# One swap in VectorE's queue: the middle job's low part ahead of the pass over the scores, in one step per head

## The chip, the cores and the metric

The kernel runs on the 8 cores of one Trainium2 chip. Each core has a matrix engine (TensorE), VectorE, ScalarE, GpSimd and SyncE, each with its own queue of instructions that it works through in order, and each waits for the others by semaphores. All eight cores run the same program on different rows. The metric is the time of one execution in microseconds on the slowest core.

## What is computed

Four blocks follow each other on a residual `x` of shape (4, 1024, 256): a resampler (cross attention with layer norms), a mixture of 64 experts, a second attention, and a feed-forward block with quantization and a convolution. The change lies in the first, the resampler. Its reference, cut to what matters:

```
xn = _layernorm(x, gamma_media, beta_media)
ln = _layernorm(latents, gamma_lat, beta_lat)
q = ln @ Wq + bq
kv_input = jnp.concatenate([xn, ln], axis=1)
kv = kv_input @ Wkv + bkv
k, v = jnp.split(kv, 2, axis=-1)
q, k, v = (to_heads(q), to_heads(k), to_heads(v))      # 8 heads of 128
q = q * DH ** (-0.5)
sim = jnp.einsum('bhid,bhjd->bhij', q, k)
attn = jax.nn.softmax(sim, axis=-1)
out = jnp.einsum('bhij,bhjd->bhid', attn, v)
out = out.transpose(0, 2, 1, 3).reshape(b, -1, INNER)
return out @ Wo + bo
```

Each of 1024 latents attends to 1178 rows (154 of the context and the 1024 latents themselves). Two cores share a batch, 512 latent rows each.

## The kernel before, in words

Products are made in float32 accuracy by splitting each operand: a high part (a rounded copy, `...h`) and a low part (the rest, `...l`), and three matmuls (high with high, high with low, low with high). The high part is made by ScalarE from a PSUM bank, the low part by VectorE, from the same bank, after it. Only then is the bank free.

The resampler (`resample_stage`) runs 32 steps `w`: 8 heads of 4 tiles of 128 latents. In a step TensorE makes the scores of tile `w`; it turns (transposes) the probabilities of tile `w - 2` in three groups, two ahead of the scores and one after; every other step it multiplies a pair of turned tiles with the values and projects the result of an earlier pair. VectorE makes the pass over the scores (`p`, L646): it copies the 1182 score columns from PSUM, scaled, with their row-wise extreme. ScalarE then takes the exponential (L495).

Between these stand the jobs: keys, queries and values of the next heads, written as a table `MAKES` by hand, up to four in a step. `jobs_of(w)` cuts them in three: `begin` (the first), `middle` (the second) and `end` (the rest). On TensorE the begin job stands ahead of the turns, the middle job behind the scores, the end jobs behind the third turned group. On ScalarE the order is begin high part, two groups, middle high part, third group, exponential, end high parts. On VectorE it is begin low part, the first two groups' low parts (`low(x, 0)` and `low(x, 1)`, L591), the pass over the scores, middle low part (L581 for values, L585 for keys and queries), `low(x, 2)` (L591, L597), end low parts.

The first 18 jobs take turns in two banks. All later ones share one bank (`bank_of`), so TensorE waits for the low part of the job before:

```
before = [j for j in range(m) if bank_of(j) == bank_of(m)]
if before:
    pe.wait_ge(job_lo, before[-1] + 1)
```

In the heads 1 to 6 (of 0 to 7) the third step (w = 6, 10, 14, 18, 22, 26) has three jobs: the next head's query at the begin, one block of values in the middle and one at the end. The following step begins with another value block. Every other step from the second head on has no end job. The names in the rows: `x_ps` are the PSUM banks, `x_vh` and `x_vl` the values' parts, `x_pth` and `x_ptl` those of the turned probabilities, `x_wvh`, `x_kvh` and so on the weights and the normed rows.

Of the kernel before, what the change touches and what calls it, by code (L numbers as in the profile page):

```python
# [30 lines left out]
TILES = OWN // P  # L31
# [33 lines left out]
def moments(own, dve, S, tiles):  # L65
    for t in tiles:
        own.step(dve.bn_stats(S.st[:, t, :], S.xres[:, t, :]))
    own.wait()
    for t in tiles:
        own.step(dve.bn_aggr(S.mv[:, t, :], S.st[:, t, :]))  # L70
# [50 lines left out]
def resample_stage(nc, A, S):  # L121
# [12 lines left out]
    with ExitStack() as ctx:  # L134
# [117 lines left out]
        def bank_of(m):  # L252

            second = 0 if m < len(ENTRY) else YB if m < EARLY else JOB
            return second if m % 2 else JOB

        def jobs_of(w):

            js = [ORDER.index(j) for j in MAKES[w]] if w < STEPS else []
            return js[0:1], js[1:2], js[2:]  # L260

        def behind(w, lag, period):

            at = w - lag
            return at // period if at >= 0 and at % period == 0 and at < STEPS else None

        def out_unit(w):

            return UNITS - 2 + w - STEPS - 1 if w > STEPS else behind(w, O_LAG, 2)

        def add_unit(w):

            return UNITS - 3 + w - STEPS if w >= STEPS else behind(w, Y_LAG, 2)
# [14 lines left out]
        def width(u):  # L288
            return PTW[u % 2]

        def job_out(m):

            kind, i, c = ORDER[m]
            b = ps[:, bank_of(m), :]
            if kind == "k":
                s = slice(c * SN, (c + 1) * SN)
                return b[:, 0:SN], kh[:, i % 2, s], kl[:, i % 2, s], S.col("bk")[:, i:i + 1]
            return b[:, 0:OWN], qh[:, i % 2, :], ql[:, i % 2, :], S.col("bq")[:, i:i + 1]
# [210 lines left out]
        def _(dve):  # L509
# [64 lines left out]
            def job(m):  # L574
                kind, i, c = ORDER[m]
                dve.wait_ge(job_hi, m + 1)
                if kind == "v":
                    s = 2 * (i % 2)
                    r = slice(0, P) if c < R_FULL else slice(2 * R_SET, 3 * R_SET)
                    dst = (vl if c < R_FULL else vh)[r, s:s + 2, c, :]  # L580
                    dve.tensor_tensor(dst, ps[r, bank_of(m), 0:PAIR].rearrange("p (s d) -> p s d", d=P), vh[r, s:s + 2, c, :].bitcast(F32),  # L581
                                      ALU.subtract).then_inc(job_lo, 1)
                else:
                    src, h, l, bias = job_out(m)
                    dve.scalar_tensor_tensor(l, src, bias, h.bitcast(F32), ALU.add, ALU.subtract).then_inc(job_lo, 1)  # L585

            def low(x, g):
                lo, hi = GRP[g]
                dve.wait_ge(hi_done, 3 * x + g + 1)
                mid = min(hi, R_FULL)  # L590
                last = dve.tensor_tensor(turn_dst(ptl, x, lo, mid), turn_src(x, g)[:, 0:mid - lo, :],  # L591
                                         turn_dst(pth, x, lo, mid).bitcast(F32), ALU.subtract)
                if hi > mid:

                    r = slice(R_SET, 2 * R_SET)
                    dst = turn_dst(pth, x, mid, hi)[r, :, :]
                    last = dve.tensor_tensor(dst, turn_src(x, g)[r, mid - lo:hi - lo, :], dst.bitcast(F32), ALU.subtract)  # L597
                last.then_inc(lo_done, 1)
# [15 lines left out]
            def out_low(u):  # L614
                dve.wait_ge(o_high, u + 1)
                dve.tensor_tensor(ol[:, 0:width(u)], ps[:, PV, 0:width(u)], oh[:, 0:width(u)].bitcast(F32), ALU.subtract).then_inc(o_split, 1)

            def halo_part(n):

                got = ps[:, PV, HY:HY + 2 * KT].rearrange("p (k c) -> p k c", c=2)[:, :, 0]  # L620
                dve.wait_ge(y_done, UPH * (n + 1))
                if n == 0:
                    dve.tensor_copy(yh[:, :], got).then_inc(yh_added, 1)
                else:
                    dve.wait_ge(yh_added, n)
                    dve.tensor_tensor(yh[:, :], yh[:, :], got, ALU.add).then_inc(yh_added, 1)  # L626

            for w in range(END):
                begin, middle, end = jobs_of(w)
                for m in begin:  # L630
                    job(m)
                u, x = out_unit(w), behind(w, TURN_LAG, 1)
                if u is not None and w <= STEPS:
                    out_low(u)
                if x is not None:
                    low(x, 0)
                    low(x, 1)
                if u is not None and w > STEPS:
                    out_low(u)
                if w < STEPS:  # L640
                    dve.wait_ge(s_done, w + 1)
                    if w == 1:
                        dve.wait_ge(ha_done, 1)
                    if w >= NP:
                        dve.wait_ge(turned, 3 * (w - NP + 1))
                    dve.tensor_scalar(p[:, w % NP, 0:3 * SN].rearrange("p (b c) -> p b c", c=SN), scores, -R_SCALE, R_BIG, ALU.mult, ALU.min,  # L646
                                      accum_out=nmx[:, w % 2:w % 2 + 1]).then_inc(s_read, 1)
                if w == 0:
                    dve.wait_ge(ha_hi, 1)
                    dve.tensor_tensor(hal[:, :], ps[:, HA, 0:KT * R_HEADS], hah[:, :].bitcast(F32), ALU.subtract).then_inc(ha_made, 1)  # L650
                for m in middle:
                    job(m)
                if u is not None and u % UPH == UPH - 1:
                    halo_part(u // UPH)
                if x is not None:
                    low(x, 2)
                for m in end:
                    job(m)
                if w == 1:
                    dve.wait_ge(hs_done, 1)  # L660
                    dve.tensor_scalar(ph[:, 0:3 * SN].rearrange("p (b c) -> p b c", c=SN), h_scores, -R_SCALE, R_BIG, ALU.mult, ALU.min,  # L661
                                      accum_out=hmx[:, :]).then_inc(hs_read, 1)
                if w == 2:
                    dve.wait_ge(h_exp, 1)
                    own.link(dve.reciprocal(hsum[:, :], hsum[:, :]))
                    dve.tensor_scalar(ph[:, DUP:DUP + R_KV], ph[:, DUP:DUP + R_KV], hsum[:, :], None, ALU.mult).then_inc(h_normed, 1)
                if w == 3:
                    dve.wait_ge(h_hi, 1)
                    n = R_FULL * R_HEADS
                    dve.tensor_tensor(hpl[:, :, :], ps[:, PV, 0:n].rearrange("p (c n) -> p c n", n=R_HEADS), hph[:, 0:R_FULL, :].bitcast(F32),  # L670
                                      ALU.subtract)
                    r = slice(R_SET, 2 * R_SET)
                    dve.tensor_tensor(hph[r, R_FULL, :], ps[r, PV, n:n + R_HEADS], hph[r, R_FULL, :].bitcast(F32), ALU.subtract).then_inc(h_lo, 1)
                if w == 5:
                    dve.wait_ge(bo_done, 1)
                    own.link(dve.tensor_tensor(tbo[:, :], ps[:, YB, 0:DIM], S.rows[:, ROW_BO0:ROW_BO0 + DIM], ALU.add))
                    dve.wait_ge(tanhed, 1)
                    dve.tensor_scalar(tbo[:, :], tbo[:, :], tg, None, ALU.mult).then_inc(tbo_made, 1)
                    dve.wait_ge(tbo_made, 1)
                    own.step(dve.tensor_tensor(xres[:, 0:TILES, :], xres[:, 0:TILES, :],  # L680
                                               tbo[:, :].unsqueeze(1).broadcast_to([P, TILES, DIM]), ALU.add))
                    own.link(dve.tensor_tensor(xres[0:1, TILES, :], xres[0:1, TILES, :], tbo[0:1, :], ALU.add))
                u = add_unit(w)
                if u is not None:
                    y_part(u)
                if u == UNITS - 2:

                    dve.wait_ge(y_added, UNITS - 1)
                    moments(own, dve, S, range(TILES // 2))
# [1544 lines left out]
```

## Time and profile before

| what | us |
|---|---|
| median of 3 runs | 552.06 |
| lowest and highest of them | 550.98, 552.97 |
| the profiled execution | 552.93 |
| its span on the slowest core (core 0) | 550.9 |
| spans of all cores | 542.5 to 550.9 |

The profile shows one execution on the slowest core. A row of the timeline gives a start and a duration in microseconds; instructions of one engine overlap a little at their ends (a matmul is reported longer than the distance to the next one), so distances are taken from start to start. The resampler's steps lie between 44 and 284 us of the span.

### The profile page before, as it was taken

Reading aid. Unit: us, or ns where it says so; the run is one execution under the profiler, and the core shown is the slowest. Engines: PE = TensorE matmul, PEld = TensorE weight load, DVE = VectorE, ACT = ScalarE, POOL = GpSimd, SP = SyncE. Lnnn points to the kernel's source line nnn. Section 1 sums busy time; section 2 is a strip of 40 time slices with the busy share of each in tenths; the row PEclk is TensorE's granted clock in tenths of the full one; section 3 lists DMA queues with packets and bytes.
Section 4 is the critical chain, followed back from the end, with each engine's and each line's share of the span. In section 5 each row is a group of like instructions: output and inputs, shape, how many; then the busy total and the mean of one; then the engine's idle time right before and its main releaser. Section 6 shows DMA issues by size and latency. Waiting matters only on the chain. (4 is left out here: it accounts for less than half of the span.)

```text
span 550.9 us, 8883 instructions; the slowest of 8 cores (542.5 to 550.9 us)
## 1 busy us (share of the span) xinstructions
PE 461.1 (84%) x3325; PEld 430.5 (78%) x3325; DVE 342.2 (62%) x741; ACT 285.6 (52%) x563; POOL 133.3 (24%) x235
## 2 busy tenths in 40 slices
PE   0499899999999999999984989999999589963724
PEld 0398689999999999999973889999999468742712
DVE  2823486667766676667856734445655757757766
ACT  1322464545555555555614865556688357724742
POOL 0401112131022202010103665537942020000002
PEclk9998999999999999999995999999999879996756
DMA  7600032101010100000006225995551000000001
GB/s 184 201 1 0 1 125 78 30 1 48 1 30 1 30 1 11 1 10 3 1 1 236 77 87 182 222 279 155 160 178 53 2 0 2 1 1 0 1 1 38
DMA packets 13777, 33.51 MB, mean 61 GB/s; under 512 B 1805, under 2 KB 5863, under 8 KB 12071
## 3 DMA queue, kind: packets, MB, share of 16 engines
q1 hardware_dynamic: 12704, 30.93, 18.7%
q10 hardware_dynamic: 1031, 2.02, 1.3%
q8 instruction: 27, 0.44, 0.3%
q14 instruction: 15, 0.12, 0.1%
HBM read 32.28 MB, written 0.66 MB: 60 GB/s over the span
## 5 line engine op out<-in xcount | busy, mean ns | idle before, releaser
L465 ACT ACTIVATE x_pth<-x_ps 128x512 fp32r<-128x512 f32 (+1 forms) x96 | 47.0, 526 | 17.9 <-PE x_ps L742 17.4
L405 POOL COPY x_p<-x_p 128x26 f32<-128x26 f32 x64 | 11.2, 207 | 185.0 <-ACT x_p L495 185.0
L591 DVE TENSOR_TENSOR x_ptl<-x_ps,x_pth 128x512 fp32r<-128x512 f32 (+1 forms) x96 | 50.1, 549 | 8.9 <-ACT x_pth L465 8.8
L1209 PE MATMUL moe_ps<-moe_xh,moe_wh 128*128 128x258 f32 x160 | 46.8, 292 | 4.8 <-DVE moe_gl L1169 3.4
L1169 DVE TENSOR_TENSOR moe_gl<-moe_ps,moe_gh 128x514 fp32r<-128x514 f32 x40 | 27.6, 692 | 34.9 <-ACT moe_gh L1092 34.9
L742 PE MATMUL x_ps<-all_ident,x_p 128*128 128x128 f32 x320 | 45.9, 274 | 1.9 <-DVE all_wraw L661 1.1
L646 DVE TENSOR_SCALAR_CACHE_REDUCE x_p<-x_ps 128x1182 f32<-128x1182 f32 x32 | 44.3, 1384 | 3.0 <-PE x_ps L754 2.1
L1209 PE MATMUL moe_ps<-moe_xh,moe_wl 128*128 128x258 f32 x160 | 45.7, 285 | 0.0
L1209 PE MATMUL moe_ps<-moe_xl,moe_wh 128*128 128x258 f32 x160 | 45.7, 285 | 0.0
L1225 PE MATMUL moe_ps<-moe_gl,moe_wh 128*128 128x256 f32 (+1 forms) x160 | 45.3, 283 | 0.0
L1225 PE MATMUL moe_ps<-moe_gh,moe_wh 128*128 128x256 f32 (+1 forms) x160 | 45.2, 283 | 0.0
L1225 PE MATMUL moe_ps<-moe_gh,moe_wl 128*128 128x256 f32 (+1 forms) x160 | 45.3, 283 | 0.0
L495 ACT ACTIVATE x_p<-x_p,x_nmx 128x1178 f32<-128x1178 f32 x32 | 40.9, 1278 | 4.7 <-DVE x_p L646 3.8
L775 PE MATMUL x_ps<-x_pth,x_vh 128*128 128x256 f32 (+1 forms) x144 | 42.5, 295 | 0.6 <-DVE x_yh L626 0.4
L775 PE MATMUL x_ps<-x_pth,x_vl 128*128 128x256 f32 (+1 forms) x144 | 40.6, 282 | 0.0
L775 PE MATMUL x_ps<-x_ptl,x_vh 128*128 128x256 f32 (+1 forms) x144 | 40.5, 281 | 0.0
L742 PEld LDWEIGHTS x_ps<-all_ident,x_p 128*128 128x128 f32 x320 | 37.0, 141 | 4.0 <-issue 1.6
L1083 ACT ACTIVATE moe_ps<-moe_ps,all_cols 128x514 f32<-128x514 f32 x40 | 26.4, 660 | 23.7 <-PE moe_ps L1209 23.7
L456 ACT ACTIVATE x_vh<-x_ps 128x256 fp32r<-128x256 f32 (+1 forms) x40 | 15.2, 382 | 43.4 <-PE x_ps L728 43.4
L1167 DVE TENSOR_TENSOR moe_ps<-moe_ps,moe_gate 128x514 f32<-128x514 f32 x32 | 22.4, 701 | 24.1 <-ACT moe_ps L1083 16.3
L754 PE MATMUL x_ps<-x_kh,x_qh 128*128 128x394 f32 x96 | 35.7, 372 | 0.5 <-DVE x_ql L585 0.5
L1209 PEld LDWEIGHTS moe_ps<-moe_xh,moe_wh 128*128 128x128 f32 x160 | 30.8, 193 | 6.0 <-issue 5.9
(390 smaller groups left out, 1442.3 us busy)
## 6 DMA issues: line engine op xcount, KB each, us to landing
moe_gate<-moe_cw_rows SPq DMA_DIRECT2D x64, 128.5 KB, 4.9
all_wraw<-in_wmoe SPq DMA_DIRECT2D x5, 1024.0 KB, 5.4
moe_raw<-in_wmoe SPq DMA_DIRECT2D x5, 1024.0 KB, 6.3
x_early<-in_wf SPq DMA_DIRECT2D x1, 2048.0 KB, 12.2
x_raw_kq<-in_wkq SPq DMA_DIRECT2D x7, 256.0 KB, 4.0
x_early<-in_xc SPq DMA_DIRECT2D x1, 1562.0 KB, 9.6
x_raw_v<-in_wv SPq DMA_DIRECT2D x4, 256.0 KB, 5.4
x_p<-in_wkT SPq DMA_DIRECT2D x1, 1024.0 KB, 15.1
```

The lines of the kernel that those rows point to most:

```text
L465: act.activation(turn_dst(pth, x, lo, hi), turn_src(x, g), ACT.Copy).then_inc(hi_done, 1)
L495: act.activation(row, row, ACT.Exp, bias=nmx[:, w % 2:w % 2 + 1], scale=-1.0, accum_out=sums[:, w % (2 * TILES):w % (2 * TILES) + 1]).then ...
L591: last = dve.tensor_tensor(turn_dst(ptl, x, lo, mid), turn_src(x, g)[:, 0:mid - lo, :], turn_dst(pth, x, lo, mid).bitcast(F32), ALU.subtract)
L646: dve.tensor_scalar(p[:, w % NP, 0:3 * SN].rearrange("p (b c) -> p b c", c=SN), scores, -R_SCALE, R_BIG, ALU.mult, ALU.min, accum_out=nmx[ ...
L742: last = pe.transpose(ps[:, TURN + (x + g) % 2, (n - lo) * P:(n - lo + 1) * P], p[:, x % NP, DUP + n * P:DUP + (n + 1) * P], ident[:, :])
L754: last = pe.matmul(scores[:, c, :], q[:, n % 2, t * P:(t + 1) * P], k[:, n % 2, c * SN:(c + 1) * SN], start=(i == 0), stop=(i == 2))
L775: pe.matmul(out, v[:, s, c, :], x[u % 2][:, c, :], start=(c == 0 and i == 0), stop=False)
L1083: act.activation(hid(u), hid(u), ACT.Silu, bias=bias).then_inc(silu_done, 1)
L1167: dve.tensor_tensor(hid(u), hid(u), halves(gate[:, q % NG, :]), ALU.mult).then_inc(gate_done, 1)
L1169: dve.tensor_tensor(halves(gl[:, u % 2, :]), hid(u), halves(gh[:, u % 2, :]).bitcast(F32), ALU.subtract).then_inc(g_split, 1)
L1209: last = pe.matmul(out, w[:, s, cut], x[:, k, cols], start=(i == 0), stop=(i == 3 * KT - 1))
L1225: last = pe.matmul(out_bank(d, half), w[:, s, cut], x[:, u % 2, out_cols(half)], start=False, stop=(u == BLOCKS - 1 and i == 2 and (half = ...
```

## The change

In the steps after the first head that have an end job, VectorE makes the middle job's low part ahead of its pass over the scores, instead of behind it.

```diff
+                first = w >= TILES and bool(end)
+                for m in middle if first else ():
+                    job(m)
                 if w < STEPS:
                     dve.wait_ge(s_done, w + 1)
...
-                for m in middle:
+                for m in () if first else middle:
                     job(m)
```

The condition holds in six steps. VectorE's queue in step 6, before (`x0_ql` is the begin job's low part, `x0_ol` the low part of an earlier attention output, `x0_ptl0` the low parts of turned groups, `x0_p` the scores' copy):

```order
83 L585 SCALAR_TENSOR_TENSOR x0_ql<-x0_ps,all_cols,x0_qh 128x512 [waits x0_job_hi,x0_dve_own]
84 L616 TENSOR_TENSOR x0_ol<-x0_ps,x0_oh 128x256 [waits x0_o_high]
85 L591 TENSOR_TENSOR x0_ptl0<-x0_ps,x0_pth0 128x4x128 [waits x0_hi_done] x2
86 L646 TENSOR_SCALAR x0_p,x0_nmx<-x0_ps 128x1182 [waits x0_turned,x0_s_done]
87 L581 TENSOR_TENSOR x0_vl<-x0_ps,x0_vh 128x2x128 [waits x0_job_hi]
```

and now:

```order
83 L585 SCALAR_TENSOR_TENSOR x0_ql<-x0_ps,all_cols,x0_qh 128x512 [waits x0_job_hi,x0_dve_own]
84 L616 TENSOR_TENSOR x0_ol<-x0_ps,x0_oh 128x256 [waits x0_o_high]
85 L591 TENSOR_TENSOR x0_ptl0<-x0_ps,x0_pth0 128x4x128 [waits x0_hi_done] x2
86 L581 TENSOR_TENSOR x0_vl<-x0_ps,x0_vh 128x2x128 [waits x0_job_hi]
87 L649 TENSOR_SCALAR x0_p,x0_nmx<-x0_ps 128x1182 [waits x0_turned,x0_s_done]
```

The last two rows have changed places, and the wait for the middle job's high part now stands ahead of the pass. The same in step 14, with the rest of the step and the begin of the next (the two `x0_vl` in one row are step 14's end job and step 15's begin job), before:

```order
155 L591 TENSOR_TENSOR x0_ptl0<-x0_ps,x0_pth0 128x4x128 [waits x0_hi_done] x2
156 L646 TENSOR_SCALAR x0_p,x0_nmx<-x0_ps 128x1182 [waits x0_turned,x0_s_done]
157 L581 TENSOR_TENSOR x0_vl<-x0_ps,x0_vh 128x2x128 [waits x0_job_hi]
158 L591 TENSOR_TENSOR x0_ptl0<-x0_ps,x0_pth0 128x128 [waits x0_hi_done]
159 L597 TENSOR_TENSOR x0_pth0<-x0_ps,x0_pth0 32x128
160 L581 TENSOR_TENSOR x0_vl<-x0_ps,x0_vh 128x2x128 [waits x0_job_hi] x2
```

and now:

```order
155 L591 TENSOR_TENSOR x0_ptl0<-x0_ps,x0_pth0 128x4x128 [waits x0_hi_done] x2
156 L581 TENSOR_TENSOR x0_vl<-x0_ps,x0_vh 128x2x128 [waits x0_job_hi]
157 L649 TENSOR_SCALAR x0_p,x0_nmx<-x0_ps 128x1182 [waits x0_turned,x0_s_done]
158 L591 TENSOR_TENSOR x0_ptl0<-x0_ps,x0_pth0 128x128 [waits x0_hi_done]
159 L597 TENSOR_TENSOR x0_pth0<-x0_ps,x0_pth0 32x128
160 L581 TENSOR_TENSOR x0_vl<-x0_ps,x0_vh 128x2x128 [waits x0_job_hi] x2
```

The third group's low part and the end job's low part keep their places behind both. ScalarE's queue in a changed step stands before and now as follows (row 104 is the middle job's high part, 106 the exponential, 107 the end job's high part and the next begin job's):

```order
104 L456 ACTIVATE x0_vh<-x0_ps 128x2x128 [waits x0_job_done]
105 L465 ACTIVATE x0_pth0<-x0_ps 128x2x128 [waits x0_turned]
106 L495 ACTIVATE x0_p,x0_sums<-x0_p,x0_nmx 128x1178 [waits x0_s_read]
107 L456 ACTIVATE x0_vh<-x0_ps 128x2x128 [waits x0_job_done] x2
108 L465 ACTIVATE x0_pth0<-x0_ps 128x4x128 [waits x0_turned] x2
```

Nothing moves there; the exponential waits for the pass (`x0_s_read`), and the end job's high part stands behind it. The queues of TensorE, GpSimd and SyncE keep their order too. Lines from 640 on have numbers higher by three in the changed kernel (the pass is L649 there).

## Rows read from the trace of the kernel before

**Rows 1.** The page's head, and its first part: busy time, share of the span, instructions.
```profile
span 550.9 us, 8883 instructions; the slowest of 8 cores (542.5 to 550.9 us)
...
PE 461.1 (84%) x3325; PEld 430.5 (78%) x3325; DVE 342.2 (62%) x741; ACT 285.6 (52%) x563; POOL 133.3 (24%) x235
```
**Rows 2.** One head's stretch: busy time (and instructions) of PE, PEld, DVE, ACT, POOL; clock; DMA.
```profile
155.00:184.00 29.00, 28.36 (x207) 27.52 (x206) 20.22 (x46) 15.46 (x31) 6.45 (x16) 1.00 0.06 15
```
**Rows 3.** Waits, 95 to 290 us: who waited for whom, us in total, times, longest.
```profile
PE x_ps L728 <- DVE x_vl L581: 3.7, 6, 0.7
```
**Rows 4.** TensorE's timeline in step 14: start, duration, engine, line, operation.
```profile
155.03 0.28 PE L728 MATMUL x_ps<-x_wvh,x_kvl 128*128 128x256 f32 x1
...
155.85 0.38 PE L742 MATMUL x_ps<-all_ident,x_p 128*128 128x128 f32 x2
156.82 0.39 PE L728 MATMUL x_ps<-x_wvh,x_kvh 128*128 128x256 f32 x1 [0.59 <-DVE x_vl L581]
157.05 0.28 PE L728 MATMUL x_ps<-x_wvl,x_kvh 128*128 128x256 f32 x1
...
157.51 0.28 PE L728 MATMUL x_ps<-x_wvh,x_kvl 128*128 128x256 f32 x1
...
159.44 0.28 PE L728 MATMUL x_ps<-x_wvh,x_kvh 128*128 128x256 f32 x1
...
160.14 1.04 PE L742 MATMUL x_ps<-all_ident,x_p 128*128 128x128 f32 x8
```
**Rows 5.** ScalarE's timeline in step 14.
```profile
155.35 0.39 ACT L456 ACTIVATE x_vh<-x_ps 128x256 fp32r<-128x256 f32 x1 [1.28 <-PE x_ps L728]
...
156.55 1.27 ACT L495 ACTIVATE x_p<-x_p,x_nmx 128x1178 f32<-128x1178 f32 x1
...
157.83 0.39 ACT L456 ACTIVATE x_vh<-x_ps 128x256 fp32r<-128x256 f32 x1
```
**Rows 6.** VectorE's timeline in step 14.
```profile
155.05 1.38 DVE L646 TENSOR_SCALAR_CACHE_REDUCE x_p<-x_ps 128x1182 f32<-128x1182 f32 x1
...
156.35 0.42 DVE L581 TENSOR_TENSOR x_vl<-x_ps,x_vh 128x256 fp32r<-128x256 f32 x1
...
156.99 0.28 DVE L597 TENSOR_TENSOR x_pth<-x_ps,x_pth 32x128 fp32r<-32x128 f32 x1
158.25 0.42 DVE L581 TENSOR_TENSOR x_vl<-x_ps,x_vh 128x256 fp32r<-128x256 f32 x1 [0.98 <-ACT x_vh L456]
```
**Rows 7.** VectorE's timeline in the first head, steps 1 and 2.
```profile
63.00 0.42 DVE L581 TENSOR_TENSOR x_vl<-x_ps,x_vh 128x256 fp32r<-128x256 f32 x1 [0.29 <-ACT x_vh L456]
63.34 1.37 DVE L661 TENSOR_SCALAR_CACHE_REDUCE all_wraw<-x_ps 8x1182 f32<-8x1182 f32 x1
...
68.10 1.38 DVE L646 TENSOR_SCALAR_CACHE_REDUCE x_p<-x_ps 128x1182 f32<-128x1182 f32 x1
...
71.19 0.42 DVE L581 TENSOR_TENSOR x_vl<-x_ps,x_vh 128x256 fp32r<-128x256 f32 x1 [0.88 <-ACT x_vh L456]
```
**Rows 8.** ScalarE's timeline in step 2.
```profile
69.52 1.28 ACT L495 ACTIVATE x_p<-x_p,x_nmx 128x1178 f32<-128x1178 f32 x1 [0.57 <-DVE x_p L646]
...
70.80 0.64 ACT L456 ACTIVATE x_vh<-x_ps 128x256 fp32r<-128x256 f32 x2
```
**Rows 9.** Timeline of all engines, steps 6 and 26, the first and the last changed.
```profile
97.17 1.38 DVE L646 TENSOR_SCALAR_CACHE_REDUCE x_p<-x_ps 128x1182 f32<-128x1182 f32 x1
...
97.39 0.38 ACT L456 ACTIVATE x_vh<-x_ps 128x256 fp32r<-128x256 f32 x1 [1.26 <-PE x_ps L728]
...
101.56 0.28 PE L728 MATMUL x_ps<-x_wvh,x_kvh 128*128 128x256 f32 x1
...
241.91 1.38 DVE L646 TENSOR_SCALAR_CACHE_REDUCE x_p<-x_ps 128x1182 f32<-128x1182 f32 x1
...
242.19 0.38 ACT L456 ACTIVATE x_vh<-x_ps 128x256 fp32r<-128x256 f32 x1 [1.27 <-PE x_ps L728]
...
246.30 0.28 PE L728 MATMUL x_ps<-x_wvh,x_kvh 128*128 128x256 f32 x1
```

## The prediction

> **What bounds the kernel now.** The page comes first: TensorE is busy 461.1 us of a span of 550.9 [rows 1]. So a change on VectorE counts only through the waits of TensorE. The change touches six steps between 96 and 247 us. A stretch of one head there (29 us, four steps) has TensorE busy 28.36 at a granted clock of 1.00, the upper of its two levels [rows 2]: it hardly stops, and whatever moves TensorE in this stretch moves all that follows. Next come the waits from 95 to 290 us: TensorE's value jobs (L728) wait for VectorE's low part (L581) six times, 3.7 us in all [rows 3]. Six times is once per changed step: this is the wait that the change goes for. Last, the three engines' own timelines in step 14 (head 3, third tile) show how the wait comes about, and what is late behind it.
>
> The step has three jobs: a q job, a middle value job and a last value job; then step 15 begins with another value job. From here on all jobs share one bank, so each waits until VectorE has made the low part of the job before. In step 14 the middle job's last matmul starts at 155.03 and ends at about 155.31; ScalarE makes its high part from 155.35 [rows 4, 5]. VectorE has begun its pass over the scores at 155.05 and gets to the low part at 156.35 [rows 6]. The last job starts at 156.82, after 0.59 us of idle; ScalarE's exponential runs from 156.55, the last job's high part from 157.83, its low part from 158.25, and step 15's first job starts at 159.44 without a wait [rows 4 to 6].
>
> **What the swap removes.** Nothing is added or dropped: six pairs of VectorE instructions change places, no DMA and no instruction of another engine moves. The low part then waits for the high part alone. High part to low part is 0.42 us start to start (157.83 to 158.25), low part to TensorE's job 0.47 (156.35 to 156.82) [rows 4 to 6]. So the last job starts at 155.35 + 0.42 + 0.47 = 156.24 in place of 156.82: 0.58 us earlier. TensorE would be ready no later than that, since its two transposes ahead start at 155.85. Were that all, six steps would give 3.5 us.
>
> Here a rule speaks for the change: the Trainium skill, Perfetto Trace Analysis, section Optimization Strategies, says that when the matmul engine idles for another engine, the engine that blocks it is the one to optimize. By that rule the sum would be a gain of 3.5 us; the trace agrees that TensorE waits there, and the rows below say that another wait takes its place.
>
> **What it moves.** VectorE's pass now waits behind the low part. Before, VectorE went into it at 155.05 with no wait; afterwards it first sits until the high part is made. Queued behind the moved wait are the pass, the low part of the last transposed group (two operations, the second from 156.99 to 157.27 [rows 6]) and the last job's low part. Who waits for those: ScalarE's exponential waits for the pass; in ScalarE's queue the high part of the last job stands behind the exponential; VectorE's low part of the last job waits for that; and TensorE's first job of step 15 waits for this low part, since the bank is the same. Before, this chain had slack: low part at 158.25 plus 0.47 is 158.72, and TensorE came at 159.44, 0.72 us later.
>
> The new chain, start to start, each link from a place where nothing else held it: middle high part to its low part 0.42; low part to the pass 0.34 (63.00 to 63.34, the same low part followed by the same kind of pass); pass to exponential 1.42 (68.10 to 69.52); exponential to a high part right behind it 1.28 (69.52 to 70.80); that to its low part 0.39 (70.80 to 71.19) [rows 7, 8]; low part to TensorE's matmul 0.47. The sum is 4.32 us from the start of the middle job's high part. In step 14 that gives 155.35 + 4.32 = 159.67 against 159.44 before: 0.23 us later, though TensorE reached the job 0.58 us earlier. In step 6 it is 97.39 + 4.32 = 101.71 against 101.56, 0.15 later, in step 26 242.19 + 4.32 = 246.51 against 246.30, 0.21 later [rows 9]; the three steps between give 0.20 to 0.21. Sum of the six: 1.21 us.
>
> To this comes TensorE's restart. Behind an idle time the second matmul comes 0.23 us after the first (156.82, 157.05), then four more take 0.46, or 0.115 each [rows 4]. Step 15's first job now begins after a stop, which it did not before: 0.11 us more, six times 0.66. The old stop at the last job stays, only shorter, so nothing comes back there. Together 1.21 + 0.66 = 1.87 us.
>
> **What hides the rest.** The delayed group's low part was done at 157.27 and will be at 155.35 + 0.76 + 1.30 + 0.58 = about 158.0 (1.30 is the pass, 155.05 to 156.35). Its first reader on TensorE is the second transposed group of step 15, in the eight transposes that start at 160.14 [rows 4]: 2 us of cover; without them it would cost up to 0.7 us a step. The exponential, later by 1.0 us, is read by GpSimd's small copies and, two steps later, by TensorE's transposes: more than 5 us of cover. The scores' bank is freed at about 157.5 and wanted after those same transposes. Step 15's work on VectorE and ScalarE starts from TensorE's jobs, so it moves with TensorE and holds nothing up by itself.
>
> **Ends of the terms.** The chain: 4.35 with 0.42 in place of 0.39 (+0.2 us over six steps); shorter than 4.32 only if a link overlaps, and I allow 0.06 (-0.4). The restart: between nothing and 0.11 a step (0 to 0.66); I take the measured one. That makes 0.8 to 2.1 us. I take 1.87.
>
> **The sum.** The profiled execution took 552.93 us, its slowest core's span 550.9; it lies 0.87 above the median 552.06 of three runs that spread from 550.98 to 552.97. On it the sum is 552.93 + 1.87 = 554.8; on the median 552.06 + 1.87 = 553.9. This is 0.34%, just over the 0.3% (1.66 us) that a measurement of this kernel can tell from no change.
>
> **Rivals.**
> First, the gain arrives (other side): the new chain doesn't hold TensorE. TensorE would reach step 15's first job at 159.44 - 0.58 = 158.86, which is 3.51 us behind the middle high part, and any gain needs the chain below 159.44 - 155.35 - 0.11 = 3.98. Full gain: 552.06 - 3.5 = 548.6. For it speaks the idle time of [rows 3] alone. (It is the outcome that the rule of the Trainium skill named above, Perfetto Trace Analysis, Optimization Strategies, leads to.) Against it stands the exponential: with 1.42 and 1.28 of pass and exponential in a row in the chain, 0.34 us would have to vanish out of 4.32. 6%.
>
> Second, no change within 0.3%: the same trade, but the restart is hidden or the links are some hundredths shorter: 0.8 to 1.6 us, 552.9 to 553.7. Since the threshold lies 0.2 us under my sum and the runs before spread over 2 us, this is likely: 38% with what the measurement's own spread adds.
>
> Third, more than the sum: the postponed work meets a third wait in step 15. The place is the second transposed group; it decides if VectorE's two operations end after 160.14 + 0.5 instead of at 158.0. Its price is bounded by the pass's postponement, 0.34 + 0.42 + 0.30 (155.35 - 155.05) = 1.06 us less the 0.34 already counted, 0.7 a step: 552.06 + 1.87 + 4.2 = 558.1. The 2 us of cover speak against it: 4%.
>
> A fall of the clock I give nothing: at 28.36 busy of 29 us it is granted 1.00 in full [rows 2], and the change adds some 0.3 us of idle to each such stretch. That the change does nothing at all is excluded by the order: the six pairs stand swapped, and the low part was what TensorE waited for.
>
> **Numbers.** Forecast 553.9: a small loss of 1.2 to 2.6 us with the spread, 52% that it shows as over 0.3%; with the third rival 56%; within 0.3% 38%; faster 6%. The range leaves out the first and the third rival and takes in the terms' ends (0.8 to 2.1) with about 0.9 us of the median's own spread: 552.0 to 555.2.
>
> **What would show it.** In the trace afterwards, in each of the six steps: the idle time ahead of the last job falls from 0.59 to about 0.1 or nothing; the pass starts 0.76 us after the middle high part instead of 0.30 ahead of it; the exponential starts about 1.0 us later and the last job's high part right behind it, without waiting for TensorE; a new wait of TensorE of some 0.6 us appears ahead of step 15's first job, put down to the same low part (L581), while the count of such waits from 95 to 290 us becomes six to twelve. From step 6's pass to step 26's the distance grows from 144.74 us (97.17 to 241.91 [rows 9]) by five times 0.3, to about 146.3. I am wrong if the new wait is missing (first rival), if the distance grows by less than 1 us (chain or restart mis-sized), or if another wait of TensorE, on transposes or scores, grows in steps 7, 11, 15 and so on (third).

## The result and the profile after

| | before | after |
|---|---|---|
| median of 14 runs, us | 552.12 | 553.9 |
| lowest and highest | 550.98, 554.65 | 552.37, 557.04 |
| profiled execution | 552.93 | 554.71 |
| slowest core's span | 550.9 | 552.6 |

The ratio is 1.0041, 95% interval 1.0027 to 1.0054: the kernel became slower by about 0.4%. The medians alone differ by 1.8 us, or 0.32%, which lies inside that interval. The forecast was 553.9. In some runs of the experiments below one die or both had a lower granted clock (0.80 against 0.94 in one of them) and a longer time; medians and ratios leave these runs out.

The profile after is that of core 1. Its steps stand at other times of the span than core 0's, so only distances are compared. First TensorE's timeline in step 14 (start, duration; PE are the matmuls, PEld the weight loads; line numbers are higher by three):

```profile
155.35 0.38 PE L745 MATMUL x_ps<-all_ident,x_p 128*128 128x128 f32 x2
155.74 0.19 PEld L731 LDWEIGHTS x_ps<-x_wvh,x_kvh 128*128 128x128 f32 x1 [0.25 <-DVE x_vl L581]
155.74 0.38 PE L731 MATMUL x_ps<-x_wvh,x_kvh 128*128 128x256 f32 x1
...
155.97 0.28 PE L731 MATMUL x_ps<-x_wvl,x_kvh 128*128 128x256 f32 x1
...
159.18 0.39 PE L731 MATMUL x_ps<-x_wvh,x_kvh 128*128 128x256 f32 x1 [0.66 <-DVE x_vl L581]
...
159.40 0.28 PE L731 MATMUL x_ps<-x_wvl,x_kvh 128*128 128x256 f32 x1
```

The idle time of 0.59 us that the matmul's row showed ahead of the end job [rows 4] is gone from that row. The stop itself is shorter, not gone: the job's weight load still waits 0.25 us for the middle low part, and the first matmul starts 0.39 us after the pair of transposes (155.35 to 155.74). That pair is reported to last until 155.73, so no idle time is left over for the matmul's row. Before the swap the same weight load waited 0.83 us (its row in step 14):

```profile
156.82 0.19 PEld L728 LDWEIGHTS x_ps<-x_wvh,x_kvh 128*128 128x128 f32 x1 [0.83 <-DVE x_vl L581]
```

A new stop of 0.66 us stands ahead of step 15's first job, put down to the value low part again (L581), now that of the end job, and the second matmul there comes 0.22 us after the first. The same step in the timelines of VectorE and ScalarE:

```profile
154.85 0.38 ACT L456 ACTIVATE x_vh<-x_ps 128x256 fp32r<-128x256 f32 x1 [1.28 <-PE x_ps L731]
155.26 0.42 DVE L581 TENSOR_TENSOR x_vl<-x_ps,x_vh 128x256 fp32r<-128x256 f32 x1 [0.64 <-ACT x_vh L456]
155.61 1.38 DVE L649 TENSOR_SCALAR_CACHE_REDUCE x_p<-x_ps 128x1182 f32<-128x1182 f32 x1
...
157.03 1.29 ACT L495 ACTIVATE x_p<-x_p,x_nmx 128x1178 f32<-128x1178 f32 x1 [0.88 <-DVE x_p L649]
157.21 0.28 DVE L597 TENSOR_TENSOR x_pth<-x_ps,x_pth 32x128 fp32r<-32x128 f32 x1
...
158.31 0.36 ACT L456 ACTIVATE x_vh<-x_ps 128x256 fp32r<-128x256 f32 x1
158.70 0.42 DVE L581 TENSOR_TENSOR x_vl<-x_ps,x_vh 128x256 fp32r<-128x256 f32 x1 [1.21 <-ACT x_vh L456]
```

VectorE now sits 0.64 us waiting for the middle high part, where it went straight into the pass before [rows 6]. The pass starts 0.76 us behind the start of that high part, not 0.30 ahead; the exponential 2.18 behind it, not 1.20 (156.55 - 155.35 [rows 5]). The end job's high part stands right behind the exponential and waits for nothing else. From the middle high part to step 15's first matmul it is 154.85 to 159.18, 4.33 us; before it was 4.09. In all six changed steps it is 4.33 or 4.34 (in step 6, the first, 96.28 to 100.61).

The waits from 95 to 290 us, which answer to [rows 3]:

```profile
ACT x_p L495 <- DVE x_p L649: 7.5, 9, 0.9
PEld x_ps L731 <- DVE x_vl L581: 6.7, 12, 0.9
PE x_ps L731 <- DVE x_vl L581: 4.0, 6, 0.7
```

and of the kernel before, for the first of these rows:

```profile
ACT x_p L495 <- DVE x_p L646: 2.3, 3, 0.8
```

TensorE's matmuls still wait six times for value low parts, 4.0 us where it was 3.7: the same number of waits in the matmuls' rows, one job further on. The weight loads wait twelve times, since they also show the 0.25 us left at each end job. ScalarE's exponential now waits for the pass in the six changed steps too, which is the middle of the mechanism.

As a ruler for the experiments serves the distance from the pass of step 5 (ahead of the first changed step) to that of step 31 (the last). VectorE's timeline before and after:

```profile
86.88 1.39 DVE L646 TENSOR_SCALAR_CACHE_REDUCE x_p<-x_ps 128x1182 f32<-128x1182 f32 x1
...
270.66 1.39 DVE L646 TENSOR_SCALAR_CACHE_REDUCE x_p<-x_ps 128x1182 f32<-128x1182 f32 x1
```
```profile
85.77 1.39 DVE L649 TENSOR_SCALAR_CACHE_REDUCE x_p<-x_ps 128x1182 f32<-128x1182 f32 x1
...
271.45 1.39 DVE L649 TENSOR_SCALAR_CACHE_REDUCE x_p<-x_ps 128x1182 f32<-128x1182 f32 x1
```

183.78 us before, 185.68 after: 1.90 us more, against 1.87 forecast. Each trace is one execution, but it holds all eight cores: before, their distances lie between 183.73 and 183.79 us, after, between 185.66 and 185.78. So this ruler reads the resampler to about 0.1 us, a good deal finer than the total time does.

### The profile page after: what moved, and what is told of

Read it like the earlier page. It is cut to its first block and busy times, and to the rows that moved or that the text cites. A ratio compares the mean times of both kernels' runs of the same rounds, so it can differ in the third digit from the quotient of the medians.

```text
span 552.6 us, 8883 instructions; the slowest of 8 cores (545.9 to 552.6 us)
## 1 busy us (share of the span) xinstructions
PE 461.9 (84%) x3325; PEld 429.6 (78%) x3325; DVE 343.7 (62%) x741; ACT 286.0 (52%) x563; POOL 133.5 (24%) x235
## 5 line engine op out<-in xcount | busy, mean ns | idle before, releaser
L649 DVE TENSOR_SCALAR_CACHE_REDUCE x_p<-x_ps 128x1182 f32<-128x1182 f32 x32 | 44.3, 1384 | 3.0 <-PE x_ps L757 2.0
```

## The experiments

The theory: TensorE's step 15 waits, through the shared bank, for the end job's low part, and in that chain stand VectorE's pass and ScalarE's exponential; the swap postpones both by about 1.0 us, of which 0.72 us was slack. Rivals: the loss comes from the later pass by another way, or the steps act on each other. Each timed ratio is against runs of the kernel before on the same chip.

### Taking the exponential out of the chain

In the changed kernel ScalarE makes the end job's high part ahead of the exponential, in the same six steps.

```diff
+                first = w >= TILES and bool(end)
+                for m in end if first else ():
+                    job(m)
                 if w < STEPS:
                     row = p[:, w % NP, DUP:DUP + R_KV]
                     act.wait_ge(s_read, w + 1)
...
-                for m in end:
+                for m in () if first else end:
                     job(m)
```

> The changed kernel, with one more change in the same six steps: ScalarE makes the end job's high part ahead of the exponential instead of behind it. Theory (the pass and the exponential stand in the chain of the end job, and through the shared bank of the next step's first job): the chain loses the exponential's 1.28 us. The end job's high part then waits only for TensorE (about 1.9 us after the middle high part's start), its low part for VectorE's pass and the third group (about 2.65 us), TensorE's next job could start 3.1 us after, and is there at 3.51 by itself. The 0.6 us of idle per step is gained and nothing is paid: 3.5 us under the kernel before, about 548.6, ratio 0.9935. Rival (the loss comes from VectorE's later pass by another way: scores' bank, third turned group, or a plain cost of the wait in its queue): the pass is as late as in the changed kernel, so the time stays at about 554, ratio 1.004.

Measured: 548.21 us (552.22 before), ratio 0.994, interval 0.992 to 0.996. The timelines of VectorE and ScalarE in step 14, and TensorE's row for step 15's first job, core 7:

```profile
155.12 0.38 ACT L456 ACTIVATE x_vh<-x_ps 128x256 fp32r<-128x256 f32 x1 [1.28 <-PE x_ps L734]
155.53 0.42 DVE L584 TENSOR_TENSOR x_vl<-x_ps,x_vh 128x256 fp32r<-128x256 f32 x1 [0.64 <-ACT x_vh L456]
155.88 1.38 DVE L652 TENSOR_SCALAR_CACHE_REDUCE x_p<-x_ps 128x1182 f32<-128x1182 f32 x1
...
157.02 0.39 ACT L456 ACTIVATE x_vh<-x_ps 128x256 fp32r<-128x256 f32 x1 [0.60 <-PE x_ps L734]
...
157.30 1.28 ACT L498 ACTIVATE x_p<-x_p,x_nmx 128x1178 f32<-128x1178 f32 x1
...
157.79 0.42 DVE L584 TENSOR_TENSOR x_vl<-x_ps,x_vh 128x256 fp32r<-128x256 f32 x1
...
158.62 0.28 PE L734 MATMUL x_ps<-x_wvh,x_kvh 128*128 128x256 f32 x1
```

The pass and the exponential are as late as in the changed kernel (0.76 and 2.18 us behind the middle high part), yet TensorE's new stop is gone; step 15's first job starts at 158.62, 3.50 us behind 155.12. The distance from step 5 to step 31 (87.91 to 268.02) is 180.11, 3.67 less than before. So the late pass does no harm by any other way: the rival falls.

### ScalarE's order alone

The same edit on the kernel before, VectorE's order untouched.

> The kernel before with the order of ScalarE alone changed in the six steps (end job's high part ahead of the exponential), VectorE as before. Theory: TensorE still waits 0.6 us for the middle job's low part behind the pass, and the end job's high part already started right when TensorE was done, so nothing is gained; the exponential is 1.5 us later, for which there is over 3 us of cover. 552.1 us, within 0.5 us, ratio 1.000. Rival (the order of ScalarE alone is what pays, the swap on VectorE adds nothing): 3 us faster, as with both.

Measured: 552.1 us (552.2 before), ratio 1.0006, interval 0.9992 to 1.002; the distance is 183.75 (87.67 to 271.42), as before. Neither edit pays alone: the swap alone loses 1.9 us, ScalarE's order alone brings nothing, both together gain 3.7.

### How much slack the chain had

On the kernel before, a useless copy is put on ScalarE ahead of the exponential in the six steps, once of 128x512 and once of 128x1024; `tiles` stands here for 2 or 4:

```diff
                     act.wait_ge(s_read, w + 1)
+                    if w >= TILES and end:
+                        act.activation(xo[:, 0:tiles, :], xo[:, 0:tiles, :], ACT.Copy)
```

> The kernel before, VectorE's order untouched, with a useless copy of 128x512 on ScalarE ahead of the exponential in the six steps: about 0.55 us. Theory: the chain from the exponential to the next step's first job has 0.72 us of slack in the kernel before, so this is hidden: 552.1 us, ratio 1.000 (within 0.001). Rival (no such slack; any delay on ScalarE costs): 6 x 0.55 = 3.3 us, ratio 1.006.

> The same with a useless copy of 128x1024, about 1.05 us, which is what the change postponed the exponential by (1.0 us). VectorE's pass stays where it was. Theory: the delay is above the slack of 0.72 by about 0.3 us, plus 0.11 of restart, six times: 2.0 to 2.8 us slower, ratio 1.004 to 1.005, the same loss as the changed kernel's though TensorE's stop at the end job stays at 0.6 us. Rival (the loss comes from VectorE's postponed pass, not from the exponential and what stands behind it): 552.1 us, ratio 1.000.

Measured: the small copy 551.5 us (552.2 before), ratio 0.9998 (0.9981 to 1.0016), distance 183.72 (85.95 to 269.67): hidden. The large one 553.5 us, ratio 1.0031 (1.0015 to 1.0048), distance 185.53 (87.36 to 272.89), 1.75 us more. All engines in step 14 with the large copy, core 6:

```profile
156.09 1.38 DVE L648 TENSOR_SCALAR_CACHE_REDUCE x_p<-x_ps 128x1182 f32<-128x1182 f32 x1
...
157.59 1.05 ACT L496 ACTIVATE x_xo<-x_xo 128x1024 f32<-128x1024 f32 x1
...
157.86 0.39 PE L730 MATMUL x_ps<-x_wvh,x_kvh 128*128 128x256 f32 x1 [0.59 <-DVE x_vl L583]
...
158.53 1.27 ACT L497 ACTIVATE x_p<-x_p,x_nmx 128x1178 f32<-128x1178 f32 x1
...
159.79 0.37 ACT L456 ACTIVATE x_vh<-x_ps 128x256 fp32r<-128x256 f32 x1
...
160.20 0.42 DVE L583 TENSOR_TENSOR x_vl<-x_ps,x_vh 128x256 fp32r<-128x256 f32 x1 [1.89 <-ACT x_vh L456]
...
160.68 0.19 PEld L730 LDWEIGHTS x_ps<-x_wvh,x_kvh 128*128 128x128 f32 x1 [0.25 <-DVE x_vl L583]
160.68 0.39 PE L730 MATMUL x_ps<-x_wvh,x_kvh 128*128 128x256 f32 x1
```

The exponential is 0.94 us later (157.59 to 158.53), the pass where it was, and the stop of 0.59 us at the end job is still there. Step 15's first job now waits for its bank (the weight load's 0.25 us at 160.68) and starts 4.29 us behind the middle high part (156.39), where it was 4.09. The loss is nearly the changed kernel's. So delaying the exponential is enough to make it, whatever else the swap gives; what the swap gains at the end job is taken back whole, since the next step's first job starts when this chain ends. A copy of 0.51 us costs nothing, one of 0.94 costs 0.29 a step: with 0.72 of slack and 0.11 of restart one expects 0.33, so the slack read off the trace holds within 0.05 us. The expectation of 2.0 to 2.8 us was too high all the same, and ratio and ruler lie under it (1.0031, 1.75 us): the copy postpones the exponential by 0.94 us, not by the 1.05 of its own duration, and with 0.94 the same sum gives 2.0.

The same small copy on the changed kernel:

> The changed kernel plus the useless copy of 128x512 on ScalarE ahead of the exponential, which postpones it by 0.5 us and cost nothing in the kernel before. Theory: with the swap the chain through the exponential has no slack left, so all of it is paid: six times 0.5 us or a little more, 3.0 to 3.3 us over the changed kernel, about 557, ratio 1.0090 to 1.0105 to the kernel before. Rival (the chain from the exponential isn't what holds TensorE): like the changed kernel, 1.004.

Measured: 558.16 us (553.34 before on this chip), ratio 1.0082, interval 1.0059 to 1.0106. The ratio's point lies under what was expected, its interval holds it; the ruler is sharper: 86.72 to 275.55, or 188.83 us, 3.15 over the changed kernel, in the range forecast. TensorE's stop grew from 0.66 to 1.17 us (all engines' timeline, step 14):

```profile
159.01 0.63 ACT L496 ACTIVATE x_xo<-x_xo 128x512 f32<-128x512 f32 x1 [0.88 <-DVE x_p L651]
159.55 1.26 ACT L497 ACTIVATE x_p<-x_p,x_nmx 128x1178 f32<-128x1178 f32 x1
...
161.69 0.39 PE L733 MATMUL x_ps<-x_wvh,x_kvh 128*128 128x256 f32 x1 [1.17 <-DVE x_vl L583]
```

The copy postpones the exponential by 0.54 us, six times 3.2: what was free before the swap is paid in full behind it.

### Three steps of six

```diff
-                first = w >= TILES and bool(end)
+                first = w in (6, 14, 22) and bool(end)
```

> The changed kernel with the swap in three of the six steps only (6, 14, 22). Theory: each swapped step costs 0.3 us by itself, so half the loss: 0.9 to 1.0 us, about 553.1, ratio 1.0017, and from step 5's pass to step 31's 184.7 us on the trace (183.8 before, 185.7 with all six). Rival (the steps act on each other, one late pass feeding the next head's): not half, either nearly nothing or nearly all of it.

Measured: 553.9 us against 553.3, ratio 1.0011, interval 0.9986 to 1.0036: the total can't tell half the loss from none. The distance can: 88.23 to 272.95, 184.72 us, 0.94 more than before and half of 1.90. So no step feeds the next: each costs its share alone.

### Beating both

With the swap and ScalarE's order, TensorE still lacked the bank at the end job: its weight load waited (the timeline of TensorE's weight loads with the end high part first):

```profile
156.01 0.19 PEld L734 LDWEIGHTS x_ps<-x_wvh,x_kvh 128*128 128x128 f32 x1 [0.25 <-DVE x_vl L584]
```

So the middle job goes between the second and third chunk of the scores:

```diff
                 for c in range(3):
+                    for m in between if c == 2 else ():
+                        job(m)
...
-                    score(w)
+                    score(w, middle if first else ())
...
-                for m in middle:
+                for m in () if first else middle:
                     job(m)
```

> The swap with the end job's high part ahead of the exponential, and in the same six steps TensorE makes the middle job between the second and the third of the scores' three chunks. Theory: the middle low part is then made before VectorE could begin its pass anyway, TensorE's next job finds its bank free, and the last stop of the step goes: 0.25 us of idle and 0.11 of restart, six times 0.36 = 2.2 us under the version without it (548.2), so about 546.0, ratio 0.989 to 0.990. Rival (TensorE's stop is gained, but the scores end 0.7 us later and hold VectorE's pass, the third group and the end low part): no gain over 548.2, ratio 0.994.

Measured: 549.3 us against 553.3, ratio 0.9923, interval 0.9894 to 0.9951. The expected ratio of 0.989 to 0.990 lies below the measured one, and the interval holds the rival's 0.994 too, so the total can't tell the two. The distance can: it is 178.62 (87.11 to 265.73), 1.49 less than with the end high part first, where 2.2 were expected. The direction was right, the gain a third smaller than expected: six times 0.25 us of idle, and no restart. TensorE's timeline in its step 14 shows why:

```profile
154.31 0.38 PE L748 MATMUL x_ps<-all_ident,x_p 128*128 128x128 f32 x2
154.44 0.37 PE L734 MATMUL x_ps<-x_wvh,x_kvh 128*128 128x256 f32 x1
154.65 0.28 PE L734 MATMUL x_ps<-x_wvl,x_kvh 128*128 128x256 f32 x1
```

There is no wait any more, and still the second matmul comes 0.21 us after the first, not 0.115: behind this pair of transposes the first matmul costs that much without any wait. The 0.11 of restart that I had added is not to be had back at this place. (In step 15 of the changed kernel it is a real cost: matmuls stand ahead of the job there, and its second matmul came 0.11 us after the first before the swap, when nothing waited.) The first matmul itself starts 0.13 us after the pair of transposes, where it was 0.39 in the changed kernel: that is the 0.25 us.

The same in steps 2 and 3 of the first head (`w >= 2` in place of `w >= TILES`):

> The same in steps 2 and 3 of the first head too, where TensorE waits 0.69 and 0.31 us for the middle low part behind the pass. There two banks take turns. Theory: up to 1.0 us of waits and 0.2 of restarts go, 0.7 to 1.2 us under the version without it, about 545, ratio 0.987 to 0.989. Rival (in the first head other waits, on the halo row's own pass and exponential, end last): no difference.

Measured: 546.8 us against 553.3, ratio 0.9878, interval 0.9846 to 0.9911, the fastest version here. From step 5 on it is equal to the last (86.95 to 265.55, 178.60). The gain of the first head is on core 0's timelines, from TensorE's first score matmul of step 2 to the pass of step 5, without the first head:

```profile
63.63 0.42 PE L762 MATMUL x_ps<-x_kh,x_qh 128*128 128x394 f32 x1
...
84.78 1.39 DVE L652 TENSOR_SCALAR_CACHE_REDUCE x_p<-x_ps 128x1182 f32<-128x1182 f32 x1
```

and with it:

```profile
60.86 0.43 PE L762 MATMUL x_ps<-x_kh,x_qh 128*128 128x394 f32 x1
...
80.76 1.39 DVE L652 TENSOR_SCALAR_CACHE_REDUCE x_p<-x_ps 128x1182 f32<-128x1182 f32 x1
```

21.15 us and 19.90: 1.25 us less, just over the upper end of the 0.7 to 1.2 expected, so the rival falls. The intervals of the two ratios overlap, so the total alone doesn't show this last step.

## Why the prediction was right, and what missed in it

- **The removed wait.** Forecast: the end job 0.58 us earlier. Measured: it starts 0.89 us behind the middle high part (154.85 to 155.74), before 1.47. That is right.
- **The new chain.** Forecast 4.32 us, measured 4.33 or 4.34 in the six steps. All six links had been read where each stood alone, four of them in the first head, and they added up.
- **The restart.** Forecast 0.11 us for step 15's first job, and so it is: the second matmul comes 0.22 us after the first there, 0.11 before. The source of the term was wrong, however. It was read at 156.82 and 157.05, behind transposes, and there 0.21 us come without any stop, as the run with the middle job in the scores showed. That the same number holds for a stop behind matmuls was luck; where the term was used for a stop behind transposes, in the expectation of that run, it failed.
- **The cover.** Third group's low part forecast to end 2.65 us behind the middle high part; it ends at 157.49, 2.64 behind. Nothing waited for it or for the scores' bank: no other wait of TensorE from 95 to 290 us grew (its transposes wait once, 0.7 us, before and after). The third rival did not occur. Nor did the clock fall: the granted clock is 1.00 in each head's stretch from step 6 to step 26 after the change, as before.
- **The sum.** 1.87 us forecast, 1.90 on the ruler, 1.8 by the medians. From step 6's pass to step 26's the forecast was about 146.3 us (97.04 to 243.41 measured: 146.37). The ends of the range, 0.8 and 2.1 us with 0.9 of spread, give 552.0 to 555.1, not 555.2, which changes nothing.
- **What missed.** The stop at the end job was to fall to about 0.1 us or nothing. In the matmuls' row it is nothing, but 0.25 us of it was left, on the weight load. The 0.59 us read from that row had understated the stop to begin with: the weight load waited 0.83 us before the swap, since the reported duration of the transposes covers the start of the stop. The sum was not hurt, since it was worked out from start to start. The count of waits had been left open, as "six to twelve"; it is six for matmuls and twelve for weight loads.
- **The rule.** The Trainium skill, Perfetto Trace Analysis, section Optimization Strategies, would have those engines optimized that block the critical path while the matmul engine idles. The gain is real here (3.7 us), but it comes only when ScalarE's queue is changed as well; with the swap alone the runs showed a loss.
- **The median and the threshold.** That the median after is 553.9, as forecast to the tenth, was luck, since single runs lie between 552.4 and 557.0. So was, as far as the total goes, that the loss stands just above 0.3%; the interval 1.0027 to 1.0054 reaches to both sides of it. What bears the forecast out is the ruler and the chain.

## What to carry to other kernels

When an instruction is moved ahead of a long one in an in-order queue, follow what the long one releases: compute the new chain to the next point at which the bound engine can be held, and compare it with when that engine would come there, not with the wait that goes away. A wait removed at one job is worth nothing if the next job's release is later; here the swap needed its counterpart in ScalarE's queue, and the pair gained 3.7 us where the swap alone lost 1.9. Where the total's spread is as large as the effect, a distance between two instructions of the same kind around the changed stretch reads it to about a tenth of a microsecond. And a stop behind transposes is read better from the weight load's row, or from start to start, than from the matmul's idle time.

## What was not expected of the hardware

After a pair of transposes the second value matmul comes 0.21 us after the first instead of 0.115, without any wait (154.44 to 154.65 above). After a stop behind matmuls it is 0.22 (159.18 to 159.40). The two look alike in a timeline, but only the second goes away with the stop.
